# Router logits of a mixture-of-experts block with the weights loaded and the activations streamed

## The chip, the cores and the metric

The kernel runs on one core of a Trainium2 chip. The metric is the device time of one execution in microseconds (us); the median of three runs is given where there are several. The engines are named TensorE (PE in the profile, PEld for its weight loads), VectorE (DVE), ScalarE (ACT), GpSimd (POOL) and SyncE (SP, which issues most transfers).

## What is computed

A gated cross-attention block, then a gated mixture-of-experts block, over 8 x 112 = 896 tokens of 512 features. The part that matters here is the start of the second block:

```python
x2 = layernorm(x1)                                # 896 x 512
logits = einsum('td,ed->te', x2, gate_w)          # 8 experts
scores = sigmoid(logits)
_, idx = top_k(scores + router_bias, 2)
w = take_along_axis(scores, idx) / sum
out = sum over the two experts of w * expert(x2) + shared(x2)
x = x1 + tanh(g_ffn) * out
```

The two experts of a token are chosen by comparing scores, so the logits are computed to nearly float32 precision.

## The kernel before

**Number formats.** Wide products are made of two rounded halves: an operand is split into hi (rounded to the format float32r) and lo (the rest), and a product is three matmuls, hi by hi, lo by hi and hi by lo (`mm3`, L182 to L184 of the profile). ScalarE makes the hi halves by a copy, VectorE the lo halves by a subtraction. Matmuls on plain float32 stand in the profile as two passes each, transposes as one.

**The stage around the change** is `out_projection`, one block of the program between two barriers. The 896 tokens are NTT = 7 tiles of 128. It projects the attention's output with `wo` (16 heads, 48 matmuls of 128x512 a tile, `heads`), adds the residual (`x1`), normalises (`normalise`, VectorE with GpSimd for the root), transposes the normalised rows with TensorE (`x2t`, L1242), and keeps the turned rows as `x2t_hi` (ScalarE, L1174) and `x2t_lo` (VectorE, L1221). Tiles 0 and 1 are projected while the weights come in. Then a loop over n = 2 to 8 is written out on every engine, and in each step TensorE does `heads` of tile n (n up to 6), the transposes of tile n - 2, and the logits of tile n - 3 (from n = 3 on). So the logits of tiles 0 to 3 have projections around them, those of tiles 4 and 5 come in steps 7 and 8, when there is nothing left to project. There `keep_busy` puts ten dummy matmuls ahead of the last transposes (step 8) and five at the end of the block (L196). The logits of tile 6 are the first work of TensorE in the next block, `shared_and_experts`.

`logits` (L1021) makes for one tile eight float32 matmuls: the loaded operand is a 128x128 piece of x2t (hi, then lo, taken as plain float32), the streamed one the 128x8 piece of `gate_w`. The result, 128 tokens by 8 experts, adds up in columns t*8 of one PSUM bank (`lbank`, bank 4, called `lb` in the next block).

```python
parts = [(m, kt) for m in (x2h, x2l) for kt in range(KT)]
for n, (m, kt) in enumerate(parts):
    mm = nc.tensor.matmul(bank[:, t * E:(t + 1) * E], f32(m[:, kt, cols]), gate_w[:, kt, :], ...)
```

**Waits that matter.** The transposes of a tile wait until x2t_lo of the tile before has read the bank (`tl`) and for the normalised rows (`ln_x`). ScalarE stores the normalised rows to memory (`x2_rows`, L1176) behind each `x2t_hi`; VectorE writes that buffer again two tiles later. `o_hi` and `o_lo` split the attention's output of a tile two steps ahead; the first of these whole tiles, tile 2, is split on VectorE right behind `normalise(0)`.

**The next block.** ScalarE splits the first two tiles of the shared expert's up weights (`up_hi`, L1459), VectorE makes `up_lo` (L1562), and TensorE's first projection there waits for it. ScalarE then takes the sigmoid of all logits, VectorE picks the experts and works out slots, GpSimd scatters them to memory and gathers weights and rows for the experts.

Of the kernel before, what the change touches and what calls it, by code (L numbers as in the profile page):

```python
# [18 lines left out]
KT = DM // 128  # L19
# [69 lines left out]
def at(b, n):  # L89

    return bass.ds(b * n, n)
# [17 lines left out]
def f32(ap):  # L109
    return ap.bitcast(F32)  # L110


def build(nc, io, out):
    with ExitStack() as ctx:
# [3 lines left out]
        def const_sb(name, shape, dt=F32):  # L118
            return ctx.enter_context(nc.sbuf_tensor(name, shape, dt))
# [23 lines left out]
        with ExitStack() as attn:  # L143
# [13 lines left out]
            "xg": [const_sb(f"x_rows{i}", [128, DM]) for i in range(2)],  # L157
            "x2_out": [ctx.enter_context(nc.semaphore(f"x2_stored{i}")) for i in range(2)],
            "gate_w": const_sb("gate_w", [128, KT, E]),
            "bias": const_sb("router_bias", [128, E]),  # L160
            "rev": const_sb("reverse_index", [128, NTT, E]),
            "token": const_sb("token", [128, NTT]),
# [29 lines left out]
def keep_busy(nc, c, bank, n):  # L192


    for _ in range(n):
        nc.tensor.matmul(bank[:], c["identr"][:], c["identr"][:].unsqueeze(1).broadcast_to([128, 4, 128]), start=True, stop=True)  # L196
# [821 lines left out]
SMALL_LOADS = len(SMALL) + 2  # L1018


def logits(nc, bank, x2h, x2l, gate_w, t):  # L1021

    cols = slice(t * 128, (t + 1) * 128)
    parts = [(m, kt) for m in (x2h, x2l) for kt in range(KT)]
    for n, (m, kt) in enumerate(parts):
        mm = nc.tensor.matmul(bank[:, t * E:(t + 1) * E], f32(m[:, kt, cols]), gate_w[:, kt, :], start=n == 0, stop=n == len(parts) - 1)
    return mm


def gather_weights(nc, dst, src, routed, i):  # L1030
# [23 lines left out]
def out_projection(nc, io, scratch, banks, c, x1, x2h, x2l, wo, up, hidden, routed):  # L1054
# [4 lines left out]
    with ExitStack() as ctx:  # L1059
# [30 lines left out]
            "o_proj", "x1_set", "ln2_st", "ln2_mv", "ln2_ve", "ln2_r", "ln2_x"))  # L1090
        t_done, th, tl = sem("x2_psum"), sem("x2_his"), sem("x2_los")
        ybank, tbank, lbank = banks[0:2], banks[2], banks[4]

        def over_steps(eng, step):

# [7 lines left out]
        with nc.Block() as block:  # L1103
# [50 lines left out]
            @block.scalar  # L1154
            def _(act):
                def o_hi(t, par, k):
                    act.wait_ge(o_in[par], k * 16)
                    act.wait_ge(proj, t - 1)
                    nc.scalar.activation(oh[par][:], oraw[par], ACT.Copy).then_inc(ohi, 1)

                for n in range(NW):
                    act.wait_ge(w_in[n % 2], 16 * (n // 2 + 1))
                    nc.scalar.activation(woh[:, n * HW:(n + 1) * HW, :], wraw[n % 2], ACT.Copy).then_inc(whi, 1)
                    cols = slice(n * HW * 128, (n + 1) * HW * 128)
                    act.wait_ge(first_in[n], 32)
                    for t in range(2):
                        nc.scalar.activation(oh[t][:, cols], oraw[t][:, cols], ACT.Copy).then_inc(fhi, 1)
                o_hi(2, 0, 1)

                def step(n, par, k):  # L1170
                    if has(n, -1):
                        o_hi(n + 1, 1 - par, k + par)
                    act.wait_ge(t_done, n - 1)
                    nc.scalar.activation(x2h[:, :, at(n - 2, 128)], tbank[:, 0:KT * 128].rearrange("p (k l) -> p k l", k=KT), ACT.Copy).then_inc(th, 1)  # L1174
                    act.wait_ge(ln_x, n - 1)
                    act.dma_start(scratch["x2"][at(n - 2, 128), :], xn[par]).then_inc(rows_out[par], 16)  # L1176

                over_steps(act, step)

            @block.vector  # L1180
            def _(dve):
# [33 lines left out]
                def step(n, par, k):  # L1215
                    if has(n, -1):
                        o_lo(n + 1, 1 - par)
                    if has(n, 1):
                        normalise(n - 1, 1 - par, k - 1 + par)
                    dve.wait_ge(th, n - 1)  # L1220
                    nc.vector.tensor_tensor(x2l[:, :, at(n - 2, 128)], tbank[:, 0:KT * 128].rearrange("p (k l) -> p k l", k=KT),  # L1221
                                            f32(x2h[:, :, at(n - 2, 128)]), ALU.subtract).then_inc(tl, 1)

                normalise(0, 0, 0)
                o_lo(2, 0)
                over_steps(dve, step)

            @block.tensor
            def _(pe):
                def heads(t, par, first, last):  # L1230
                    for h in range(first, last):
                        cols = slice(h * 128, (h + 1) * 128)
                        mm = mm3(nc, ybank[par][:], oh[par][:, cols], ol[par][:, cols], woh[:, h, :], wol[:, h, :], h == 0, h == NH - 1)
                    if last == NH:
                        mm.then_inc(proj, 1)

                def x2t(t, par):
                    pe.wait_ge(ln_x, t + 1)
                    if not is_first(t):
                        pe.wait_ge(tl, t)  # L1240
                    for kt in range(KT):
                        mm = nc.tensor.transpose(tbank[:, kt * 128:(kt + 1) * 128], xn[par][:, kt * 128:(kt + 1) * 128], c["ident"][:])  # L1242
                    mm.then_inc(t_done, 1)

                keep_busy(nc, c, banks[7], 14)
                for n in range(NW):
                    pe.wait_ge(wlo, n + 1)
                    for t in range(2):
                        pe.wait_ge(flo, n * 2 + t + 1)
                        heads(t, t, n * HW, (n + 1) * HW)  # L1250

                def step(n, par, k):
                    if has(n, 0):
                        pe.wait_ge(olo, n - 1)
                        pe.wait_ge(x1_set, n - 1)
                        heads(n, par, 0, NH)
                    if not has(n, 1):
                        keep_busy(nc, c, banks[7], 10)
                    x2t(n - 2, par)
                    if n >= 3:  # L1260
                        pe.wait_ge(tl, n - 2)
                        pe.wait_ge(routed["small_in"], SMALL_LOADS * 16)
                        logits(nc, lbank, x2h, x2l, routed["gate_w"], n - 3)

                over_steps(pe, step)
                keep_busy(nc, c, banks[7], 5)


def shared_and_experts(nc, io, scratch, out, banks, c, x1, x2h, x2l, spare, up, hidden, routed, dense):
# [4 lines left out]
    with ExitStack() as ctx:  # L1274
# [52 lines left out]

        small_in, down_raw_in = routed["small_in"], sem("down_raw_in")
        uphi, uplo, dhi, dlo = sem("up_his"), sem("up_los"), sem("down_his"), sem("down_los")
        cleared, lgt, chain = sem("cleared"), sem("logits"), sem("router_step")  # L1330
        sigm, picked, counted, placed = sem("sigmoid"), sem("experts_picked"), sem("pairs_counted"), sem("slots_placed")
        emptied, scattered, table_in = sem("table_emptied"), [sem(f"table_scattered{i}") for i in range(TOPK)], sem("table_in")
        wset, xset = sem("weight_index_set"), sem("token_index_set")
# [36 lines left out]
        with nc.Block() as block:  # L1370
# [83 lines left out]
            def _(act):  # L1454
# [42 lines left out]
                    nc.scalar.activation(hh[t], hidden[:, :, t * 128:(t + 1) * 128], ACT.Copy).then_inc(shi, 1)  # L1497

                split(0)
                split(1)  # L1500
                act.wait_ge(lgt, 1)
                nc.scalar.activation(sc[:], lb[:, 0:NTT * E].rearrange("l (b e) -> l b e", b=NTT), ACT.Sigmoid).then_inc(sigm, 1)
# [245 lines left out]
            def _(pe):  # L1748
# [52 lines left out]
                    if last == NJ:  # L1801
                        mm.then_inc(d_done, 1)

                logits(nc, lb, x2h, x2l, routed["gate_w"], NTT - 1).then_inc(lgt, 1)
                for j in range(NJ):
                    pe.wait_ge(uplo, j + 1)
                    wh, wl = uph[j % 2], upl[j % 2]
# [91 lines left out]
```

## Time and profile before

| what | value |
|---|---|
| median of three runs | 916.65 us (916.26 to 918.11) |
| the profiled execution, its own time | 916.25 us |
| its span in the profile | 914.5 us |
| its mean granted TensorE clock | 0.986 of full speed |
| TensorE busy | 858.2 us, 94% |
| VectorE, ScalarE, GpSimd busy | 614.6, 472.5, 366.9 us |
| instructions | 13047 |

The profile shows one execution. Its span runs from the first to the last instruction; the execution's own time has 1.75 us around it. Times in rows are us from the span's start. Busy shares are means over stages with different limits; what a change is worth is read in its own stage. Matmuls are pipelined, so a row's duration overlaps the next; the distance between two starts is what one costs.

### The profile page before, as it was taken

To read this page: it belongs to the slowest core of one execution; us is meant where nothing else is said; L and a number is where in the kernel's file an instruction comes from. 1 tells how busy PE (TensorE), PEld (TensorE's weight loads), DVE (VectorE), ACT (ScalarE), POOL (GpSimd) and SP (SyncE) were. 2 spreads that over 40 slices of the span, in tenths; PEclk is the share of its full clock that TensorE was granted. 3 is DMA by queue.
4 is the path that set the end of the run, shared out by engine and by line. 5 is a ranking of instruction groups with operands and counts; after the bars stand their busy time and mean duration, and the time that the engine had idled before them with its cause. 6 is when DMAs were issued, how large, how long until landed. Compare 5 with 4: busy or idle time off the path is not lost. (4 is left out here: it accounts for less than half of the span.)

```text
span 914.5 us, 13047 instructions
## 1 busy us (share of the span) xinstructions
PE 858.2 (94%) x4405; PEld 727.5 (80%) x4405; DVE 614.6 (67%) x1220; ACT 472.5 (52%) x841; POOL 366.9 (40%) x436
## 2 busy tenths in 40 slices
PE   4899999799999999999999988899999799999998
PEld 3678886588888888888888876688889688999875
DVE  5888754476767767666677764533266388999965
ACT  2543224366566666666666764221132387888840
POOL 2658762344444353535353220000107535555323
PEclk9999999999999999999999999899999989999999
DMA  7134456221312112121300027544130624222336
GB/s 267 47 143 162 157 180 175 54 76 41 95 42 78 58 55 81 54 73 55 81 22 21 25 83 244 139 128 161 41 117 2 233 79 167 72 91 71 109 105 195
DMA packets 69985, 93.19 MB, mean 102 GB/s; under 512 B 30832, under 2 KB 45856, under 8 KB 67744
## 3 DMA queue, kind: packets, MB, share of 16 engines
q1 hardware_dynamic: 59488, 72.34, 25.1%
q0 software_dynamic: 9424, 18.18, 6.7%
q10 hardware_dynamic: 1008, 1.84, 0.5%
q8 instruction: 36, 0.59, 0.3%
q14 instruction: 29, 0.24, 0.1%
HBM read 102.58 MB, written 27.62 MB: 142 GB/s over the span
## 5 line engine op out<-in xcount | busy, mean ns | idle before, releaser
L741 POOL TENSOR_SCALAR probs<-probs,row_inv 112x487 f32<-112x487 f32 x128 | 86.9, 692 | 170.2 <-DVE row_inv L871 170.2
L807 ACT ACTIVATE probs<-bank,neg_bias,rq 112x487 f32<-112x487 f32 x128 | 97.1, 759 | 41.6 <-DVE neg_bias L887 39.5
L784 ACT ACTIVATE p_t_hi<-bank 125x448 fp32r<-125x448 f32 x128 | 69.8, 545 | 50.7 <-PE bank L962 50.7
L861 DVE TENSOR_TENSOR p_t_lo<-bank,p_t_hi 125x448 fp32r<-125x448 f32 x128 | 79.4, 620 | 17.7 <-ACT p_t_hi L784 15.1
L878 DVE CUSTOM_DVE_ANT_0 bank<-bank,mask 112x487 f32<-112x487 f32 x128 | 84.9, 664 | 4.3 <-PE bank L184 4.3
L962 PEld LDWEIGHTS bank<-ident,probs 112*125 112x125 f32 x512 | 75.6, 188 | 5.9
L182 PE MATMUL bank<-wctx_hi,ctx_t_hi 128*125 128x512 f32 x192 | 79.1, 412 | 1.0 <-DVE k_tok L829 0.7
L184 PE MATMUL bank<-wctx_hi,ctx_t_lo 128*125 128x512 f32 x192 | 75.6, 394 | 0.0
L183 PE MATMUL bank<-wctx_lo,ctx_t_hi 128*125 128x512 f32 x192 | 75.6, 394 | 0.0
L962 PE MATMUL bank<-ident,probs 112*125 112x112 f32 x512 | 75.2, 269 | 0.0
L182 PE MATMUL bank<-w_hi,xt_hi 128*128 128x512 f32 x168 | 68.4, 407 | 7.2 <-DVE w_lo L426 6.6
L1651 DVE TENSOR_TENSOR expert_up_lo<-expert_raw,expert_up_hi 128x1408 fp32r<-128x1408 f32 x42 | 67.8, 1615 | 9.4 <-ACT expert_up_hi L1466 9.4
L183 PE MATMUL bank<-w_lo,xt_hi 128*128 128x512 f32 x168 | 67.4, 401 | 0.0
L184 PE MATMUL bank<-w_hi,xt_lo 128*128 128x512 f32 x168 | 67.3, 401 | 0.0
L182 PE MATMUL bank<-expert_up_hi,xg_t_hi 128*128 128x352 f32 x168 | 57.3, 341 | 6.5 <-DVE xg_t_lo L1660 6.5
L1466 ACT ACTIVATE expert_up_hi<-expert_raw 128x1408 fp32r<-128x1408 f32 x42 | 57.9, 1378 | 8.6 <-DMA expert_raw<-in_wup,weight_index 8.6
L182 PE MATMUL bank<-k_t_hi,q_t_hi 128*112 128x488 f32 x128 | 54.4, 425 | 4.4 <-DVE q_t_lo L857 1.9
L333 POOL TENSOR_TENSOR q_out<-rope_a,rope_b 128x512 f32<-128x512 f32 x35 | 44.8, 1293 | 32.0 <-DVE rope_b L500 19.5
L182 PE MATMUL bank<-p_t_hi,v_tok_hi 125*128 125x448 f32 x128 | 50.7, 396 | 5.4 <-DVE p_t_lo L861 4.1
L183 PE MATMUL bank<-expert_up_lo,xg_t_hi 128*128 128x352 f32 x168 | 55.0, 327 | 0.0
L184 PE MATMUL bank<-expert_up_hi,xg_t_lo 128*128 128x352 f32 x168 | 54.9, 327 | 0.0
L408 ACT ACTIVATE sq<-bank 128x512 f32<-128x512 f32 x35 | 20.8, 597 | 63.9 <-PE bank L184 45.9
(226 smaller groups left out, 2299.9 us busy)
## 6 DMA issues: line engine op xcount, KB each, us to landing
wraw<-in_wqkv SPq DMA_DIRECT2D x8, 1024.0 KB, 5.3
q_roped<-q_out SPq DMA_DIRECT2D x28, 256.0 KB, 2.0
q_tok<-q_roped SPq DMA_DIRECT2D x8, 896.0 KB, 5.6
attn_t<-o_t SPq DMA_DIRECT2D x32, 224.0 KB, 2.4
ctx_raw<-in_ctxt SPq DMA_DIRECT2D x8, 750.0 KB, 4.7
expert_rows<-wo_raw SPq DMA_DIRECT2D x21, 256.0 KB, 2.0
expert_raw<-attn_t SPq DMA_DIRECT2D x3, 1024.0 KB, 6.2
up_raw<-in_sw SPq DMA_DIRECT2D x5, 512.0 KB, 5.2
```

Of the source, the lines that this page charges most:

```text
L182: nc.tensor.matmul(out, wh, xh, start=start, stop=False)
L183: nc.tensor.matmul(out, wh, xl, start=False, stop=False)
L184: return nc.tensor.matmul(out, wl, xh, start=False, stop=stop)
L333: nc.gpsimd.tensor_tensor(qo[buf][:], ra[buf][:], rb[buf][:], ALU.add).then_inc(roped, 1)
L741: nc.gpsimd.tensor_scalar(p[:, 0:NKEY], p[:, 0:NKEY], ri[:, col:col + 1], 1.0, ALU.mult, ALU.mult).then_inc(normed, 1)
L784: nc.scalar.activation(pT[g % 2][0][:, :, h * L:(h + 1) * L], pbank[h % 2][0:CR, 0:NKT * L].rearrange("r (t l) -> r t l", t=NKT), ACT.Copy ...
L807: nc.scalar.activation(Pm[(g % 2) * REP + h][:, 0:NKEY], sbank[h % 2][0:L, 0:NKEY], ACT.Exp, bias=nb[:, col:col + 1], scale=c["rq"][:, bas ...
L861: nc.vector.tensor_tensor(pT[g % 2][1][:, :, h * L:(h + 1) * L], pbank[h % 2][0:CR, 0:NKT * L].rearrange("r (t l) -> r t l", t=NKT), f32(p ...
L878: nc.vector.tensor_tensor_reduce(out=scores, in0=scores, in1=mask[:], scale=1.0, scalar=MASKED, op0=ALU.add, op1=ALU.max, accum_out=mx[:, ...
L962: mm = nc.tensor.transpose(pbank[h % 2][0:CR, t * L:(t + 1) * L], p[:, t * CR:(t + 1) * CR], c["ident"][0:L, 0:L])
L1466: nc.scalar.activation(wuh[i % 2][:, up_cols(p)], raw[i % 2][:, up_cols(p)], ACT.Copy).then_inc(eup_hi, 1)
L1651: V.tensor_tensor(wul[i % 2][:, cols], raw[i % 2][:, cols], f32(wuh[i % 2][:, cols]), ALU.subtract).then_inc(eup_lo, 1)
```

## The change

The two operands change places. A new tile `gate_hl` holds the hi and lo halves of the router weights side by side, 16 columns for each of the four pieces of 128 features. They are loaded, and the 128 tokens of x2t hi and lo are streamed, in float32r. The result is turned: 16 rows (8 of the hi weights, 8 of the lo weights) by 128 tokens, in a part of the same bank that alternates between two places. ScalarE copies it to SBUF (`turned`, in unused columns of the buffer `wo_raw`), and a small float32 matmul with a 16x8 matrix of two identities (`fold`) turns it back and adds the halves into the old place. That fold comes one step later, ahead of the next tile's logits; the fold of tile 5 is the last instruction of the block, behind the five dummies, and that of tile 6 follows its logits at once in the next block.

```diff
+def router_parts(spare):
+    turned = [spare[0:2 * E, 3, i * 128:(i + 1) * 128] for i in range(2)]
+    fold = spare[0:2 * E, 3, 384:384 + E]
+    return turned, fold
-def logits(nc, bank, x2h, x2l, gate_w, t):
+def turned_logits(nc, bank, x2h, x2l, gwhl, t):
     cols = slice(t * 128, (t + 1) * 128)
-    parts = [(m, kt) for m in (x2h, x2l) for kt in range(KT)]
+    out = bank[0:2 * E, 128 + (t % 2) * 128:256 + (t % 2) * 128]
+    parts = [(m, kt) for kt in range(KT) for m in (x2h, x2l)]
     for n, (m, kt) in enumerate(parts):
-        mm = nc.tensor.matmul(bank[:, t * E:(t + 1) * E], f32(m[:, kt, cols]), gate_w[:, kt, :], start=n == 0, stop=n == len(parts) - 1)
+        mm = nc.tensor.matmul(out, gwhl[:, kt, :], m[:, kt, cols], start=n == 0, stop=n == len(parts) - 1)
     return mm
+def fold_logits(nc, bank, turned, fold, t):
+    return nc.tensor.matmul(bank[:, t * E:(t + 1) * E], turned[t % 2], fold, start=True, stop=True)
...
 # out_projection, ScalarE, step n, behind x2t_hi and ahead of the store of x2 rows
+                    if n == 2:
+                        act.wait_ge(routed["small_in"], SMALL_LOADS * 16)
+                        nc.scalar.activation(gwhl[:, :, 0:E], routed["gate_w"][:], ACT.Copy).then_inc(gw_hi, 1)
+                    if n >= 3:
+                        act.wait_ge(lt_done, n - 2)
+                        if n >= 5:
+                            act.wait_ge(lg_done, n - 4)
+                        nc.scalar.activation(turned[(n - 3) % 2], lbank[...], ACT.Copy).then_inc(lt_read, 1)
...
 # out_projection, VectorE: in step 2 behind x2t_lo; and behind normalise(0)
+                    if n == 2:
+                        dve.wait_ge(gw_hi, 1)
+                        nc.vector.tensor_tensor(gwhl[:, :, E:], routed["gate_w"][:], f32(gwhl[:, :, 0:E]), ALU.subtract).then_inc(gw_lo, 1)
...
+                nc.vector.tensor_tensor(fold, c["ident"][0:2 * E, 0:E], c["ident"][0:2 * E, E:2 * E], ALU.add).then_inc(folds, 1)
...
 # out_projection, TensorE, step n, behind the transposes
+                    if n >= 4:
+                        folded(n - 4)
                     if n >= 3:
                         pe.wait_ge(tl, n - 2)
-                        pe.wait_ge(routed["small_in"], SMALL_LOADS * 16)
-                        logits(nc, lbank, x2h, x2l, routed["gate_w"], n - 3)
+                        pe.wait_ge(gw_lo, 1)
+                        if n >= 5:
+                            pe.wait_ge(lt_read, n - 4)
+                        turned_logits(nc, lbank, x2h, x2l, gwhl, n - 3).then_inc(lt_done, 1)
                 over_steps(pe, step)
                 keep_busy(nc, c, banks[7], 5)
+                folded(NTT - 2)
...
 # shared_and_experts, ScalarE and TensorE
                 split(0)
+                act.wait_ge(lt_done, 1)
+                nc.scalar.activation(turned[(NTT - 1) % 2], lb[...], ACT.Copy).then_inc(lt_read, 1)
                 split(1)
...
-                logits(nc, lb, x2h, x2l, routed["gate_w"], NTT - 1).then_inc(lgt, 1)
+                turned_logits(nc, lb, x2h, x2l, gwhl, NTT - 1).then_inc(lt_done, 1)
+                pe.wait_ge(lt_read, 1)
+                fold_logits(nc, lb, turned, fold, NTT - 1).then_inc(lgt, 1)
```

TensorE in a step of the loop with projections on both sides (tile 2; `ident,shared_hidden` are the transposes, `wo_hi,o_hi` the projections), before:

```order
L1242 MATMUL bank<-ident,shared_hidden 128x128 [waits x2_los,ln2_x]
L1242 MATMUL bank<-ident,shared_hidden 128x128 x3
L1026 MATMUL bank<-gate_w,x2t_hi 128x8 [waits small_in,x2_los]
L1026 MATMUL bank<-gate_w,x2t_hi 128x8 x3
L1026 MATMUL bank<-gate_w,x2t_lo 128x8 x4
L182 MATMUL bank<-wo_hi,o_hi 128x512 [waits x1_set,o_los]
```

and now (`wo_raw` is the fold, whose two operands lie in that buffer):

```order
L1271 MATMUL bank<-ident,shared_hidden 128x128 [waits x2_los,ln2_x]
L1271 MATMUL bank<-ident,shared_hidden 128x128 x3
L1042 MATMUL bank<-wo_raw 128x8 [waits logits_t_read,fold_set]
L1036 MATMUL bank<-x2t_hi,gate_w_hl 16x128 [waits logits_t_read,gate_w_lo,x2_los]
L1036 MATMUL bank<-x2t_lo,gate_w_hl 16x128
...
L183 MATMUL bank<-wo_hi,o_hi 128x512 [waits x1_set,o_los]
```

Eight matmuls with 8 streamed columns became eight with 128, hi and lo in turn, and the fold of the tile before stands ahead of them.

TensorE at the end of the block and the entry to the next (`identr` are the dummies, `up_hi` the shared expert), before:

```order
L196 MATMUL bank<-identr 128x512 x5
L1103 UNCONDITIONAL_BRANCH
L1747 UNCONDITIONAL_BRANCH [waits barrier_Pool_Activation_PE_DVE_SP_release]
L1026 MATMUL bank<-gate_w,x2t_hi 128x8 x4
L1026 MATMUL bank<-gate_w,x2t_lo 128x8 x4
L182 MATMUL bank<-x2t_hi,up_hi 128x448 [waits up_los]
```

and now:

```order
L197 MATMUL bank<-identr 128x512 x5
L1042 MATMUL bank<-wo_raw 128x8 [waits logits_t_read,fold_set]
L1120 UNCONDITIONAL_BRANCH
L1790 UNCONDITIONAL_BRANCH [waits barrier_Pool_Activation_PE_DVE_SP_release]
L1036 MATMUL bank<-x2t_hi,gate_w_hl 16x128
...
L1042 MATMUL bank<-wo_raw 128x8 [waits last_logits_t_read]
L183 MATMUL bank<-x2t_hi,up_hi 128x448 [waits up_los]
```

The fold of tile 5 stands behind the dummies and ahead of the barrier; that of tile 6 waits for ScalarE's copy ahead of the first projection.

ScalarE in the last step and behind the entry, now:

```order
L1191 ACTIVATE x2t_hi<-bank 128x4x128 [waits x2_psum]
L1199 ACTIVATE wo_raw<-bank 16x128 [waits logits_folded,logits_t]
L1201 DMA x_rows<-shared_hidden 128x512 [waits ln2_x]
L1120 UNCONDITIONAL_BRANCH
L1494 UNCONDITIONAL_BRANCH [waits barrier_Pool_Activation_PE_DVE_SP_release]
L1500 ACTIVATE up_hi<-up_raw 128x1024 [waits up_in0]
L1542 ACTIVATE wo_raw<-bank 16x128 [waits last_logits_t]
L1500 ACTIVATE up_hi<-up_raw 128x1024 [waits up_in1]
```

The copy of a tile's turned logits stands between its x2t_hi and the store of the rows, and that of tile 6 between the two up_hi.

## Rows read from the trace of the kernel before

**Rows 1.** The page's first part: busy time of each engine, share, instructions.

```profile
PE 858.2 (94%) x4405; PEld 727.5 (80%) x4405; DVE 614.6 (67%) x1220; ACT 472.5 (52%) x841; POOL 366.9 (40%) x436
```

**Rows 2.** Timeline of TensorE, one tile: start, us, line, instruction, count.

```profile
624.80 0.60 PE L1242 MATMUL bank<-ident,shared_hidden 128*128 128x128 f32 x4
625.24 0.96 PE L1026 MATMUL bank<-gate_w,x2t_hi 128*128 128x8 f32 x8
...
626.94 0.48 PE L182 MATMUL bank<-wo_hi,o_hi 128*128 128x512 f32 x1
627.26 0.40 PE L183 MATMUL bank<-wo_lo,o_hi 128*128 128x512 f32 x1
...
637.71 0.39 PE L184 MATMUL bank<-wo_hi,o_lo 128*128 128x512 f32 x1
```

**Rows 3.** Waits in the output projection: total us, times, longest.

```profile
ACT x2t_hi L1174 <- PE bank L1242: 59.3, 7, 12.5
```

**Rows 4.** Timeline of TensorE, last steps and entry to the next block.

```profile
651.07 0.60 PE L1242 MATMUL bank<-ident,shared_hidden 128*128 128x128 f32 x4
...
653.21 0.63 PE L1242 MATMUL bank<-ident,shared_hidden 128*128 128x128 f32 x4
...
655.39 2.54 PE L196 MATMUL bank<-identr 128*128 128x512 f32 x10
657.76 0.60 PE L1242 MATMUL bank<-ident,shared_hidden 128*128 128x128 f32 x4
...
659.91 1.41 PE L196 MATMUL bank<-identr 128*128 128x512 f32 x5
661.61 1.03 PE L1026 MATMUL bank<-gate_w,x2t_hi 128*128 128x8 f32 x8 [0.30 <-PEq L1103]
...
663.96 0.66 PE L182 MATMUL bank<-x2t_hi,up_hi 128*128 128x448 f32 x1 [0.42 <-DVE up_lo L1562]
```

**Rows 5.** Timelines of VectorE and ScalarE around the same stretch, idle time and releaser.

```profile
584.21 2.29 DVE L1185 TENSOR_TENSOR o_lo<-expert_raw,o_hi 128x2048 fp32r<-128x2048 f32 x1 [0.56 <-ACT o_hi L1159]
...
652.35 0.69 DVE L1221 TENSOR_TENSOR x2t_lo<-bank,x2t_hi 128x512 fp32r<-128x512 f32 x1
...
656.38 0.68 DVE L1221 TENSOR_TENSOR x2t_lo<-bank,x2t_hi 128x512 fp32r<-128x512 f32 x1
...
662.68 2.36 DVE L1562 TENSOR_TENSOR up_lo<-up_raw,up_hi 128x1024 fp32r<-128x1024 f32 x2 [2.96 <-ACT up_hi L1459]
...
661.59 2.00 ACT L1459 ACTIVATE up_hi<-up_raw 128x1024 fp32r<-128x1024 f32 x2 [2.59 <-PEq L1103]
...
667.94 2.34 ACT L1504 ACTIVATE down_hi<-expert_raw 128x2560 fp32r<-128x2560 f32 x1 [2.82 <-DMA expert_raw<-in_sw2t]
```

**Rows 6.** Stretches: us, busy (instructions) of each engine, granted clock, DMA share, GB/s.

```profile
664.00:667.40 3.40, 3.40 (x9) 3.02 (x10) 2.97 (x11) 1.11 (x2) 0.00 (x0) 0.51 1.04 392
667.60:715.00 47.40, 47.40 (x237) 43.83 (x236) 24.32 (x77) 12.41 (x16) 17.44 (x15) 1.00 0.16 54
```

**Rows 7.** Timeline of TensorE, the first expert's 24 matmuls, first and last.

```profile
722.94 0.32 PE L182 MATMUL bank<-expert_up_hi,xg_t_hi 128*128 128x352 f32 x1
...
726.63 0.32 PE L184 MATMUL bank<-expert_up_hi,xg_t_lo 128*128 128x352 f32 x1
```

**Rows 8.** Timeline of TensorE, shared down projection: around three 64-row matmuls.

```profile
886.50 0.40 PE L184 MATMUL bank<-down_hi,expert_up_lo 128*128 128x512 f32 x1
886.82 0.50 PE L182 MATMUL bank<-down_hi,expert_up_hi 64*128 64x512 f32 x1
...
887.73 0.50 PE L182 MATMUL bank<-down_hi,expert_up_hi 128*128 128x512 f32 x1
888.06 0.40 PE L183 MATMUL bank<-down_lo,expert_up_hi 128*128 128x512 f32 x1
```

**Rows 9.** DMA issues of the stage: issuer, count, KB each, median us to landing.

```profile
x_rows<-shared_hidden ACTq DMA_DIRECT2D x7, 256.0 KB, 2.0
```

More of the change, by code:

```diff
@@ L159, in build @@
             "gate_w": const_sb("gate_w", [128, KT, E]),
+            "gate_hl": const_sb("gate_w_hl", [128, KT, 2 * E], F32R),
             "bias": const_sb("router_bias", [128, E]),
@@ L1092, in out_projection @@
         ybank, tbank, lbank = banks[0:2], banks[2], banks[4]
+        gwhl, (turned, fold) = routed["gate_hl"], router_parts(wo["raw"])
+        gw_hi, gw_lo, folds, lt_done, lt_read, lg_done = (sem(n) for n in ("gate_w_hi", "gate_w_lo", "fold_set", "logits_t", "logits_t_read", "logits_folded"))
         def over_steps(eng, step):
@@ L1174, in step @@
                     nc.scalar.activation(x2h[:, :, at(n - 2, 128)], tbank[:, 0:KT * 128].rearrange("p (k l) -> p k l", k=KT), ACT.Copy).then_inc(th, 1)
+                    if n == 2:
[5 more added lines that the diff above has]
+                            act.wait_ge(lg_done, n - 4)
+                        nc.scalar.activation(turned[(n - 3) % 2], lbank[0:2 * E, 128 + (n - 3) % 2 * 128:256 + (n - 3) % 2 * 128], ACT.Copy).then_inc(lt_read, 1)
                     act.wait_ge(ln_x, n - 1)
@@ L1250, in _, with folded @@
                         heads(t, t, n * HW, (n + 1) * HW)
+                def folded(t):
+                    pe.wait_ge(folds, 1)
+                    pe.wait_ge(lt_read, t + 1)
+                    fold_logits(nc, lbank, turned, fold, t).then_inc(lg_done, 1)
                 def step(n, par, k):
@@ L1329, in shared_and_experts @@
         uphi, uplo, dhi, dlo = sem("up_his"), sem("up_los"), sem("down_his"), sem("down_los")
+        gwhl, (turned, fold) = routed["gate_hl"], router_parts(spare)
         cleared, lgt, chain = sem("cleared"), sem("logits"), sem("router_step")
+        lt_done, lt_read = sem("last_logits_t"), sem("last_logits_t_read")
         sigm, picked, counted, placed = sem("sigmoid"), sem("experts_picked"), sem("pairs_counted"), sem("slots_placed")
@@ L1499, in _ @@
                 split(0)
+                act.wait_ge(lt_done, 1)
+                nc.scalar.activation(turned[(NTT - 1) % 2], lb[0:2 * E, 128 + (NTT - 1) % 2 * 128:256 + (NTT - 1) % 2 * 128], ACT.Copy).then_inc(lt_read, 1)
                 split(1)
```

## The prediction

> **What bounds the kernel now.** I read the page first: TensorE is busy 858.2 of 914.5 us, 94% [rows 1], so time taken off TensorE counts unless another engine is about to make it wait. Next the timeline of TensorE in the output projection, where six of the seven tiles get their logits: the 48 projection matmuls of a tile, 626.94 to 637.71, follow one another every 0.227 us ((637.71 - 627.26)/46), the transposes and logits stand ahead of them, and no row has an idle time [rows 2]. The waits confirm it: ScalarE spends 59.3 us waiting for the seven groups of transposes of x2 [rows 3]. While there are projections left, this stage goes at TensorE's pace.
>
> That ends at 651.07. From there TensorE has only transposes, logits and dummy matmuls [rows 4], and VectorE nearly sets the pace: x2t_lo of tile 4 ends at 652.35 + 0.69 = 653.04, just ahead of the transposes at 653.21 that need its bank; x2t_lo of tile 5 ends at 657.06, 0.7 us ahead of those at 657.76 [rows 4, 5]. The block ends when TensorE's last dummy does; the next block enters at 661.61. Its first projection waits until 663.96 for up_lo, which waits for up_hi [rows 4, 5]. After that TensorE is busy without a break up to 715 [rows 6], so what the stage gains moves everything behind it: the router's chain too starts from that entry.
>
> **Removed.** A tile's logits are 16 passes, a load of 128 columns and 8 streamed ones each: 625.24 to 626.94 is 1.70 us, 0.106 a pass. The first projection after them is followed at 0.32 instead of 0.227, 0.09 more [rows 2]. So 1.79 us a tile.
>
> **Added on TensorE.** Eight matmuls that load 16 columns and stream 128 in the rounded format, and from tile 1 on one fold of the tile before.
>
> - Pitch p of the streamed matmuls. The trace has none so narrow. 512 columns come every 0.227 us [rows 2], 352 every 0.160 ((726.63 - 722.94)/23) [rows 7]: 0.00042 a column, so 0.067 at 128. Ends: 0.058 if it fell in proportion from 352, and 0.227 if a narrow one were no cheaper than 512 columns. I take 0.067, as both rows lie on a line of columns plus a small constant. The Trainium skill, TensorE: Matmul & The Clock Gate, Back-to-back issue gap, speaks against this: it states about 81 ns for a load and matmul pair at 128 columns. By it the gain below would be 1.6 us instead of 2.2. It also states about 131 ns at 512, where this trace has 227, so I stay with the rows.
> - The fold has 128 loaded and 8 streamed columns, two passes: 0.21 us by the old logits.
> - Changing the part of the array in use. The nearest rows are the 64-row matmuls of the shared down projection: the five steps from 886.50 to 888.06, in and out again, take 1.56 us where five of 0.227 would take 1.14 [rows 8]. That is 0.2 us per change. The fold contracts 16 rows, the streamed logits write 16 partitions; I charge 0.2 for each of three changes: into the fold, on to the logits, and back. What the rows do not show is a change by output width alone. The other end is nothing for it, which would raise the gain by 0.9 us (0.31 at tile 0, 0.11 twice, 0.2 twice before dummies). The Trainium skill, TensorEngine Tiling (Array Packing), Key Properties, states that changing the tiling mode, and not just the tile, drains TensorE. By that rule the sum is 2.2, without it 3.1; rows 8 agree with it where they can.
>
> **Sum.** Steps with projections behind: tile 0 costs 0.4 + 8p, tiles 1 and 2 cost 0.41 + 0.4 + 8p each. Against 3 x 1.79 that gains 3.35 - 24p = 1.74 us.
>
> The last steps, on the old clock: fold and logits after 651.50 end at 652.65, but the transposes of tile 5 still wait for x2t_lo at 653.04, say 653.12 instead of 653.21. Cutting those logits by 0.56 us thus buys 0.09; VectorE is late next. Then 0.44, fold 0.41, logits 0.74 and ten dummies (0.2 + 2.37) put tile 6's transposes at 657.28 instead of 657.76; x2t_lo of tile 5, 657.06, is no obstacle. Then 0.44, 0.41, 0.74, five dummies 0.2 + 1.14, and the fold of tile 5 that now stands behind them, 0.41: 660.62. The old end of the dummies was 659.91 + 1.14 = 661.05. Gain 0.43, in general 1.51 - 16p.
>
> Tile 6, behind the entry: its logits end 0.74 us in; ScalarE copies the 16 rows behind its first up_hi, about 1.07 + 0.3 us in; the fold ends near 1.9. The projection waits for up_lo until 2.35 anyway, so this costs nothing, with 0.4 us of cover. ScalarE's scores come perhaps 0.5 us later; it then idles 2.82 us for the down weights [rows 5], so that is covered too.
>
> Total: 4.86 - 40p = 2.2 us.
>
> **Edits at nothing.** On ScalarE the copy of each tile stands between x2t_hi and the store of x2 rows, and waits for the logits about 1 us; the o_hi behind it is held as long, against 59.3 us of waiting there [rows 3]. The store of tile 4, issued near 652.9 and landing 2.0 us later [rows 9], is there before VectorE overwrites the buffer just ahead of 656.38. Building the fold matrix, one small VectorE instruction, stands ahead of the first o_lo of a whole tile, for which TensorE does wait; VectorE idles 0.56 us there for o_hi [rows 5], so it fits. Splitting gate_w takes one small instruction on ScalarE and one on VectorE in step 2, where ScalarE is soon waiting for transposes again [rows 3]. SP's and POOL's queues are unchanged. Each new TensorE wait is on a copy one step old, except the fold behind the last dummies, whose 1.3 us cover the copy (ready about 0.3 us after the logits), and tile 6's above.
>
> The profiled execution took 916.25 us, 914.5 of it span; the median shown is 916.65. Minus 2.2: 914.05 on the profiled one, **914.5** on the median.
>
> **Rivals.**
>
> 1. The slow stretch goes (0.20). From 664.00 to 667.40 the granted clock is 0.51, the 1.2 GHz level, and nine projections take its 3.40 us, 0.378 each, where 237 matmuls later take 47.40, 0.200 each [rows 6]: 9 x 0.178 = 1.6 us. Ahead of it lies the thin patch around the entry: dummies to 661.05, then eight-column logits and a wait. The change streams 128 columns eight times there. If TensorE then keeps 2.4 GHz, VectorE's chain is PE-paced there, so it counts in full: 912.9. Against it: the entry and the wait for up_lo stay.
> 2. A middling pitch (0.22): p between 0.076 and 0.122, as in the 0.11 of the float32 transposes (0.44 for four [rows 2]). At 0.11 the gain is 0.5: 916.2. The skill's figure above lies in this case.
> 3. Narrow rounded matmuls are dear (0.15), the slower side. Break-even is p = 0.122. At 0.227, the width of 512 columns, the logits of tile 3 end at 653.93, the transposes of tile 5 slip 1.0 us further, tile 6's logits use up their cover by 0.5: 4.86 - 9.08 - 1.5 = -5.7, 922.4. For it: not one such matmul below 352 columns is in the trace. Against it: pitch follows width at 352 and 512.
> 4. No effect at the end (0.05). TensorE later waits on the router's chain of stores and gathers; if something there were not timed from the entry, the 2.2 us would be waited away: 916.65. All of it that I found starts from the entry, so this is small.
>
> **Numbers.** Forecast 0.38, rivals 0.20, 0.22, 0.15, 0.05. A measurement of this kernel tells about 0.2%, 1.8 us, from no change. Faster by more: most of the forecast's case (0.33, its gain is only just over) and 0.19 of rival 1, 0.52. Slower: rival 3 and 0.03 of rival 2 with larger changes of mode, 0.18. The rest, 0.30, is within. The range goes from 912.3 (rival 1 with somewhat cheaper changes of mode) to 918.5 (p of about 0.17), which leaves out most of rival 3 and little else. Faster and within 0.2% hold most of the chance; the forecast's own range is 913.7 to 915.0 (p of 0.058 with tile 0's and one more change free, to p of 0.081).
>
> **What would show it.** Streamed logits every 0.06 to 0.08 us and 0.2 us at each change; the step of a tile with a fold shorter by 0.45; tile 5's transposes released by x2t_lo; the entry 2.2 us earlier; the wait for up_lo unchanged at 2.35 after it. The prediction is wrong if p is above 0.12, if the projections show waits for o_lo or for the copies, or if the clock around the entry differs.

## The result and the profile after

The change takes 913.23 us in the median of five runs (911.01 to 915.28), against 916.65 (915.37 to 918.62) of the kernel before in the same set: a ratio of 0.9955 with a 95% interval of 0.9939 to 0.9971, so 2.7 to 5.6 us faster. A second set gave 912.03 against 916.33, 0.9952 (0.9937 to 0.9967). 914.5 was predicted; the sign and the place were right, the size of the gain was not: 2.2 us forecast, about 4 measured.

The profiled execution was the slowest of its five, 915.28 us with a span of 913.5. So the spans (914.5 before) say little, and I read distances between marks instead: the starts of the transposes of a tile, of the first instruction behind the entry, and of the first projection there. The page's engine line answers to [rows 1]:

```profile
PE 855.4 (94%) x4363; PEld 722.2 (79%) x4363; DVE 614.9 (67%) x1222; ACT 474.3 (52%) x849; POOL 367.1 (40%) x436
```

The timeline of TensorE in the output projection, tile 0's transposes to those of tile 3, answers to [rows 2]. Behind tile 1's come the logits of tile 0, which have no fold ahead of them, and a tile later the fold of tile 0 and the logits of tile 1:

```profile
603.58 0.60 PE L1271 MATMUL bank<-ident,shared_hidden 128*128 128x128 f32 x4
...
614.93 0.60 PE L1271 MATMUL bank<-ident,shared_hidden 128*128 128x128 f32 x4
615.29 0.30 PE L1036 MATMUL bank<-x2t_hi,gate_w_hl 128*16 128x128 f32 x1
615.43 0.22 PE L1036 MATMUL bank<-x2t_lo,gate_w_hl 128*16 128x128 f32 x1
...
615.79 0.22 PE L1036 MATMUL bank<-x2t_lo,gate_w_hl 128*16 128x128 f32 x1
615.85 0.45 PE L183 MATMUL bank<-wo_hi,o_hi 128*128 128x512 f32 x1
...
626.85 0.60 PE L1271 MATMUL bank<-ident,shared_hidden 128*128 128x128 f32 x4
627.38 0.38 PE L1042 MATMUL bank<-wo_raw 16*128 16x8 f32 x2
627.70 0.23 PE L1036 MATMUL bank<-x2t_hi,gate_w_hl 128*16 128x128 f32 x1
...
628.13 0.22 PE L1036 MATMUL bank<-x2t_lo,gate_w_hl 128*16 128x128 f32 x1
628.19 0.45 PE L183 MATMUL bank<-wo_hi,o_hi 128*128 128x512 f32 x1
...
639.19 0.60 PE L1271 MATMUL bank<-ident,shared_hidden 128*128 128x128 f32 x4
```

The transposes of tiles 0 and 1 before:

```profile
600.32 0.60 PE L1242 MATMUL bank<-ident,shared_hidden 128*128 128x128 f32 x4
...
611.67 0.60 PE L1242 MATMUL bank<-ident,shared_hidden 128*128 128x128 f32 x4
```

Streamed matmuls start every 0.06 us ((615.79 - 615.43)/6). From transposes to transposes a tile without fold takes 626.85 - 614.93 = 11.92 us, one with fold 12.34. Before, a tile with logits took 13.13 (611.67 to 624.80, the next start being in [rows 2]), and in both kernels the step from tile 0's to tile 1's, which holds no logits, takes 11.35 (603.58 to 614.93, and 600.32 to 611.67 before). So a tile's logits cost 1.78 us before, 0.57 now, and 0.99 with a fold: a fold is 0.42. The streamed matmuls themselves are 0.49 of the 0.57.

The tail, the same timeline from tile 4's transposes on, answers to [rows 4]:

```profile
651.53 0.60 PE L1271 MATMUL bank<-ident,shared_hidden 128*128 128x128 f32 x4
...
653.65 0.63 PE L1271 MATMUL bank<-ident,shared_hidden 128*128 128x128 f32 x4 [0.62 <-DVE x2t_lo L1246]
...
655.01 2.55 PE L197 MATMUL bank<-identr 128*128 128x512 f32 x10
657.67 0.63 PE L1271 MATMUL bank<-ident,shared_hidden 128*128 128x128 f32 x4
...
659.03 1.38 PE L197 MATMUL bank<-identr 128*128 128x512 f32 x5
660.34 0.38 PE L1042 MATMUL bank<-wo_raw 16*128 16x8 f32 x2
661.05 0.22 PE L1036 MATMUL bank<-x2t_hi,gate_w_hl 128*16 128x128 f32 x1 [0.32 <-PEq L1120]
...
662.29 0.38 PE L1042 MATMUL bank<-wo_raw 16*128 16x8 f32 x2 [0.61 <-ACT wo_raw L1542]
663.40 0.47 PE L183 MATMUL bank<-x2t_hi,up_hi 128*128 128x448 f32 x1 [0.72 <-DVE up_lo L1605]
```

VectorE's x2t_lo of tile 5, from the timeline of VectorE, answers to the third row of [rows 5]:

```profile
656.84 0.69 DVE L1246 TENSOR_TENSOR x2t_lo<-bank,x2t_hi 128x512 fp32r<-128x512 f32 x1
```

From tile 4's transposes to the entry of the next block (661.05) it is 9.52 us, 10.54 before; the first projection still comes 2.35 after the entry, and it is up_lo that it waits for. Tile 5's transposes wait 0.62 us for x2t_lo, 2.12 after tile 4's (2.14 before). Those of tile 6 stand right behind the end of x2t_lo of tile 5 (657.53).

| in the profile, us | before | after |
|---|---|---|
| transposes of tile 1 to tile 4 | 39.40 | 36.60 |
| transposes of tile 4 to the entry | 10.54 | 9.52 |
| entry to the first projection | 2.35 | 2.35 |
| tile 1's transposes to the first projection | 52.29 | 48.47 |
| tile 1's transposes to the end | 302.83 | 298.57 |

The gain is 3.82 us at the first projection, 4.26 at the end. Where the last 0.44 comes from, behind the first projection, is not shown. Up to tile 1's transposes TensorE does the same work in both, but the profile after comes there 3.26 us later, 614.93 against 611.67. That has to be explained before single runs can be read.

### The profile page after: what moved, and what is told of

Its sections match the earlier page's. It is cut to its first block and busy times, and to the rows that moved or that the text cites. A ratio compares the mean times of both kernels' runs of the same rounds, so it can differ in the third digit from the quotient of the medians.

```text
span 913.5 us, 12983 instructions
## 1 busy us (share of the span) xinstructions
PE 855.4 (94%) x4363; PEld 722.2 (79%) x4363; DVE 614.9 (67%) x1222; ACT 474.3 (52%) x849; POOL 367.1 (40%) x436
```

## The experiments

**The change once more, and what runs differ by.** The same kernel, for a second profile.

> The changed kernel once more, for a second profile. Theory A (the gain is TensorE's time for the logits, carried one for one): from the transposes of tile 1 to those of tile 4 36.6 us as in the first profile (39.40 before), from there to the entry of the next block 9.5 (10.54 before), the whole 3.3 to 3.9 us under the kernel before. Rival B (the gain is a clock that happened to be better elsewhere): the two stretches repeat, but the whole comes out within 1 us of before in this set.

36.60 and 9.51 us again, and 48.46 from tile 1's transposes to the first projection. The gain in the median is 4.3, somewhat over the 3.3 to 3.9 expected. Rival B falls: the whole is 4.3 us under the kernel before, not within 1, and the marks repeat to 0.01 us. What does not repeat is the time ahead of them, 612.92 here. The granted clock by stretches says why; first the profile of the result, then the second one (columns: width, busy us and instructions of TensorE, granted clock, DMA share, GB/s):

```profile
22.00:32.00 10.00, 7.65 (x31) 0.83 0.00 0
162.00:177.00 15.00, 9.88 (x40) 0.77 0.10 32
555.00:575.00 20.00, 14.82 (x58) 0.91 0.91 291
584.00:598.00 14.00, 10.83 (x35) 0.76 0.39 100
655.00:672.00 17.00, 15.23 (x78) 0.90 0.50 180
```

```profile
22.00:32.00 10.00, 8.15 (x39) 1.00 0.06 24
162.00:177.00 15.00, 9.42 (x42) 0.89 0.12 35
555.00:575.00 20.00, 16.47 (x65) 0.91 0.90 288
584.00:598.00 14.00, 10.36 (x33) 0.76 0.55 155
655.00:672.00 17.00, 15.24 (x78) 0.90 0.48 164
```

The clock is lost in equal pieces: 10 x 0.17 = 1.7 us, 15 x 0.23 = 3.4, 20 x 0.09 = 1.8, 14 x 0.24 = 3.4. Each is one or two stretches at 0.5, the 1.2 GHz level, that cost 1.7 us of clock each, like the one of [rows 6]. In the profile of the result they stand around waits of TensorE of 2.35, 3.07, 2.88 and 3.17 us. The first profile has six ahead of tile 1's transposes, the second four: the pair at 162 to 177 is a single one there, and that at 22 to 32 is missing. Over all thirteen profiles of this case:

| slow stretches ahead of tile 1's transposes | where these start, us |
|---|---|
| 3 | 610.24, 610.19, 610.37, 610.90 |
| 4 | 611.67 (before), 612.92, 612.82, 612.73, 611.89 |
| 5 | 614.97 (before again), 613.69 |
| 6 | 614.93 (after), 614.20 |

So the marks spread over almost 5 us ahead of any logits, and the number of slow stretches carries most of that, though not all: with four of them they differ by 1.25 us, and the kernel before with five stands where the change does with six. A single time can't rank two versions here; the distances between marks can.

**The tiles apart.** Streamed logits for tiles 0 to 2 and the old ones for the rest, and the other way round:

```diff
+STREAMED = (0, 1, 2)        # the other run: (3, 4, 5, 6)
...
-    if n >= 3:
+    if n >= 3 and n - 3 not in STREAMED:
+        pe.wait_ge(tl, n - 2)
+        logits(nc, lbank, x2h, x2l, routed["gate_w"], n - 3)
+    elif n >= 3:
...
```

> Streamed logits for tiles 0 to 2 only; tiles 3 to 6 get the old ones. Theory A: the stretch from the transposes of tile 1 to those of tile 4 keeps its 36.6 us; from there to the entry about 10.9 (10.54 of before, and 0.4 for the fold of tile 2 that falls into it). Rival C (what the tail gains is set by the clock or by VectorE's phase there, not by the tail's own logits): the tail takes 9.5 as in the change.

> The old logits for tiles 0 to 2, streamed ones for tiles 3 to 6. Theory A: 39.4 us from the transposes of tile 1 to those of tile 4, as before; then about 9.1 to 9.5 to the entry (no fold of tile 2 in it, and VectorE's x2t_lo of tile 5 is what the transposes of tile 6 wait for). Rival C: the tail goes back to 10.5.

With the first three, the stretch of tiles 1 to 4 takes 36.60 us; with the last four 39.40. In the tail the last four give 9.53, as in the change. The first three missed my 10.9: 12.65 to the entry. This is the timeline of TensorE there:

```profile
650.80 0.60 PE L1284 MATMUL bank<-ident,shared_hidden 128*128 128x128 f32 x4
...
653.45 0.63 PE L1284 MATMUL bank<-ident,shared_hidden 128*128 128x128 f32 x4
...
655.63 3.91 PE L197 MATMUL bank<-identr 128*128 128x512 f32 x10
659.34 0.86 PE L1284 MATMUL bank<-ident,shared_hidden 128*128 128x128 f32 x4
...
663.45 1.03 PE L1048 MATMUL bank<-gate_w,x2t_hi 128*128 128x8 f32 x8 [0.30 <-PEq L1132]
```

The fold of tile 2 accounts for 0.5 (2.65 from transposes to transposes, 2.14 before). The ten dummies then take 3.71 us instead of 2.37 [rows 4], and the transposes behind them 0.70 instead of 0.44: a slow stretch (granted clock 0.57 from 656 to 660), which no other run has at this place. Without its 1.6 us the tail would be 11.05. So it is not the 9.5 of rival C, and each group of tiles carries its own part of the gain.

**Padding.** The split weights get zeros up to 128 loaded columns and the fold 128 rows, so that TensorE's whole array is in use throughout.

```diff
-            "gate_hl": const_sb("gate_w_hl", [128, KT, 2 * E], F32R),
+            "gate_hl": const_sb("gate_w_hl", [128, KT, 128], F32R),
...
-    turned = [spare[0:2 * E, 3, i * 128:(i + 1) * 128] for i in range(2)]
-    fold = spare[0:2 * E, 3, 384:384 + E]
+    turned = [spare[:, 3, i * 128:(i + 1) * 128] for i in range(2)]
+    fold = spare[:, 3, 384:384 + E]
...
```

> The split weights padded with zeros to 128 loaded columns, and a fold of 128 rows, so that TensorE's whole array is in use in every matmul. My prediction charged 0.2 us for each change of the part in use. If a change by output width costs nothing and the fold's change by rows about 0.1 (Theory A, as read from the profile of the change): a tile without fold takes 11.92 us plus 8 times what the wider load adds to the pitch of 0.061, and a tile with fold 0.1 to 0.2 less than 12.34 plus the same. If the change by width does cost something that was hidden there (Rival D): a tile without fold gets shorter than 11.92 by more than 0.1. Pitch: 0.061 to 0.067 if it follows the streamed columns alone, up to 0.106 if the load of 128 columns sets it, as in the old logits.

The pitch went to 0.11 us. Its timeline of TensorE in the step without fold:

```profile
610.19 0.60 PE L1273 MATMUL bank<-ident,shared_hidden 128*128 128x128 f32 x4
610.55 0.31 PE L1036 MATMUL bank<-x2t_hi,gate_w_hl 128*128 128x128 f32 x1
610.69 0.27 PE L1036 MATMUL bank<-x2t_lo,gate_w_hl 128*128 128x128 f32 x1
...
611.36 0.27 PE L1036 MATMUL bank<-x2t_lo,gate_w_hl 128*128 128x128 f32 x1
```

(611.36 - 610.69)/6 = 0.112, with the same 128 streamed columns. So in a series of such short matmuls 128 loaded columns hold the pitch at 0.11, as in the old logits (0.106 a pass, with 8 streamed), and with 16 it falls to 0.06. What sets the 0.06 that is left is not shown: no run streams another width past 16 loaded columns. The step takes 12.24, 0.89 over the 11.35 without logits, just eight pitches; the narrow one's 0.57 holds 0.08 over its eight. For the change by output width, there and back, I had charged 0.4. Not even the 0.08 is its price, by the starts: it stands at the first of the eight, which is followed at 0.14 (615.29 to 615.43), and in the padded run, where the width does not change, the first is followed at 0.14 as well. A tile with fold takes 12.45, so the 128-row fold costs 0.2 instead of 0.42.

The padded run also parts the gain. It loads 128 columns as the old logits do, but makes eight passes where they make sixteen. So of the 1.21 us that tile 0 saves (1.78 to 0.57), 0.89 come with half the passes and 0.32 with loading 16 columns. The old order of the operands, with both halves of the weights streamed side by side in the rounded format, would also have eight passes; no run tries it, so how much of the 0.89 needs the exchange is not shown.

The Trainium skill, TensorE: Matmul & The Clock Gate, LDWEIGHTS, has the load take 1/1.2 ns a loaded column, whatever the rows. By it 128 columns take 107 ns, as an estimate; the padded run agrees with its 0.112 us. The figure of the Trainium skill that the prediction weighed (same title, Back-to-back issue gap), 81 ns for a pair at 128 columns, fits neither run; the distances measured decide, and they differ by what is loaded.

**The fold alone with 128 rows.**

> Only the fold uses all 128 rows (the matrix has zeros in the rows that nothing is written to); the streamed logits keep their 16 loaded columns. Theory A, by the padded run: the fold's changes of rows cost 0.2 us in all, so a tile with fold takes 12.13 to 12.15 instead of 12.34, one without 11.92 still. Rival D (the 0.2 saved by padding came from the streamed logits' columns instead): 12.34 stays.

Here the logits keep their 16 columns. Tiles with fold take 12.03 and 12.02, that without 11.92:

```profile
624.74 0.60 PE L1271 MATMUL bank<-ident,shared_hidden 128*128 128x128 f32 x4
625.18 0.29 PE L1042 MATMUL bank<-wo_raw 128*128 128x8 f32 x2
625.32 0.22 PE L1036 MATMUL bank<-x2t_hi,gate_w_hl 128*16 128x128 f32 x1
625.38 0.22 PE L1036 MATMUL bank<-x2t_lo,gate_w_hl 128*16 128x128 f32 x1
```

The transposes are followed by the fold after 0.44 us (0.53 in the change) and the fold by the logits after 0.14 (0.32). A fold costs 0.11 in this form: 0.31 us of the 0.42 came from using 16 of the rows, even more than the 0.2 expected. So rival D falls. Here TensorE goes from a fold of 128 output columns to logits of 16, and the first of these is followed at 0.06 at once: again no price for the width. The same adding, with zeros in the fold matrix for the unused rows, is a gain of 0.3 us a tile.

**The streamed matmuls five times over.**

```diff
-    for n, (m, kt) in enumerate(parts):
+    for n, (m, kt) in [p for _ in range(5) for p in enumerate(parts)]:
         mm = nc.tensor.matmul(out, gwhl[:, kt, :], m[:, kt, cols], start=n == 0, stop=n == len(parts) - 1)
```

> Each tile's eight streamed matmuls are issued five times over, the last time giving the result: 32 more of 0.061 us, 1.95 us a tile. Theory A (this time lies on the path that sets the end, one for one): 36.6 + 3 x 1.95 = 42.5 us from the transposes of tile 1 to those of tile 4; in the tail the waits of TensorE for x2t_lo (0.6 us twice) absorb part, so some 4.6 us more there; behind the entry 1.95 less the 0.7 us of waiting for up_lo, 1.2; together 11.7 us more than the change at equal numbers of slow-clock stretches (each is worth 1.7). Rival E (something off TensorE takes over, so that the 3.8 us saved in the trace are only partly worth their size): under 8 us.

42.36 us for tiles 1 to 4 (42.5 expected), and 17.45 from there to the first projection, 5.6 over the change (4.6 + 1.2 expected). That is 59.81 from tile 1's transposes to the first projection, 11.34 more:

```profile
610.37 0.60 PE L1271 MATMUL bank<-ident,shared_hidden 128*128 128x128 f32 x4
...
652.73 0.60 PE L1271 MATMUL bank<-ident,shared_hidden 128*128 128x128 f32 x4
...
670.18 0.47 PE L183 MATMUL bank<-x2t_hi,up_hi 128*128 128x448 f32 x1
```

The time: 921.47, a ratio of 1.0062 (1.0038 to 1.0085), 1.1% over the change's 0.9952 (0.9937 to 0.9967), 10 us. These intervals leave room for rival E's 8 us; the trace does not. From the first projection to the end this profile takes 247.4 us, and the five others without a slow stretch behind the entry take 247.3 to 249.1 (250.1 and 250.5 in the change's two, which have one). So no part of the 11.34 is seen to be taken back behind the first projection, and time added to the logits is paid in full up to there. That the 1.3 missing in the medians is one slow stretch is likely, but not shown.

**Without the five dummies.**

```diff
                 over_steps(pe, step)
-                keep_busy(nc, c, banks[7], 5)
                 folded(NTT - 2)
```

> The five dummy matmuls at the end of the block are left out. Theory A: the fold of tile 5 then waits for ScalarE's copy, about 0.6 us behind its logits, so the entry comes 0.7 us earlier at most. Rival F (the dummies keep the clock): with a longer idle piece of TensorE at the entry a slow-clock stretch of 3.4 us stays or comes behind it, 1.7 us of loss; without it the 0.7 us are kept.

Rival F. The first projection comes 47.73 after tile 1's transposes, 0.73 earlier, but two slow stretches in one piece lie there (granted clock 0.53 from 658 to 665.1) where the change has one: 12 projections at 0.37 instead of 9. In the timeline the clock falls among the streamed logits of tile 6, which TensorE enters after waits of 0.45 and 0.32 us, and starts 0.06 apart become 0.10:

```profile
658.23 0.22 PE L1036 MATMUL bank<-x2t_hi,gate_w_hl 128*16 128x128 f32 x1
...
658.60 0.31 PE L1036 MATMUL bank<-x2t_lo,gate_w_hl 128*16 128x128 f32 x1
...
660.46 0.74 PE L183 MATMUL bank<-x2t_hi,up_hi 128*128 128x448 f32 x1 [0.51 <-DVE up_lo L1604]
...
665.10 0.43 PE L183 MATMUL bank<-x2t_hi,up_hi 128*128 128x448 f32 x1
```

The thirteenth projection, the first at full clock again, comes 52.37 after tile 1's transposes, 52.50 in the change. So 0.13 of the 0.73 is left there; the longer slow stretch eats the gain and no more. The run took 912.74 us. One profile doesn't show that it is so each time, as the stretch behind the entry comes and goes in other versions too.

**All folds late.** Each tile gets its own place for the copied rows, tile 6's streamed logits another bank, and all seven folds stand behind tile 6's logits, in TensorE's wait for up_lo.

```diff
-                    if n >= 4:
-                        folded(n - 4)
...
                 turned_logits(nc, banks[5], x2h, x2l, gwhl, NTT - 1).then_inc(lt_done, 1)
+                for t in range(NTT - 1):
+                    fold_logits(nc, lb, turned, fold, t)
                 pe.wait_ge(lt_read, 1)
...
```

> All seven folds stand behind tile 6's streamed logits, in TensorE's wait for up_lo; each tile has its own place for the copied rows. Theory A: steps without fold take 11.92, so 35.76 us instead of 36.60 from the transposes of tile 1 to those of tile 4; the tail loses the fold in front of the entry, about 0.7 us; seven folds of 0.1 to 0.2 us end near 2.3 us after the entry, so the first projection stays at 2.35 or slips up to 0.3. Together 1.2 to 1.5 us under the change at equal numbers of slow stretches. Rival E: under 0.5 us.

Tiles 1 to 4 take 35.76 us, and the first projection comes 46.86 after tile 1's transposes, 1.60 less than in the change (1.2 to 1.5 expected). The seven folds take 1.72 us there, 0.25 each instead of 0.42, as one follows another, and end where up_lo does:

```profile
656.97 1.72 PE L1042 MATMUL bank<-wo_raw 16*128 16x8 f32 x14
658.75 0.47 PE L183 MATMUL bank<-x2t_hi,up_hi 128*128 128x448 f32 x1
```

908.0 us, a ratio of 0.9902 (0.987 to 0.9935). By the medians that is over 4 us under the change's ratios, where the marks give 1.60; the intervals are too wide to settle the difference. In the trace some of it lies behind the first projection: from there to the end it takes 248.1 us, 250.1 and 250.5 in the change's two. The slow stretch behind the entry is absent here, but the second profile of this version, below, has it and takes 247.6. So the cause of that part stays open.

**Late folds and two banks for the transposes.**

```diff
-                    if not is_first(t):
-                        pe.wait_ge(tl, t)
+                    if not is_first(t, 2):
+                        pe.wait_ge(tl, t - 1)
                     for kt in range(KT):
-                        mm = nc.tensor.transpose(tbank[:, ...
+                        mm = nc.tensor.transpose(tbanks[t % 2][:, ...
...
```

> The late folds of the run before, and beside them the transposes take two banks in turn and VectorE's wait for them is one step looser, so that TensorE's transposes of tiles 5 and 6 no longer wait for x2t_lo of the tile just before. Theory A (what is left of the tail's cut stops at VectorE's bank): the transposes of tile 5 come right behind the logits of tile 3, 1.0 us earlier, those of tile 6 some 0.6 earlier, the entry 0.5 to 0.6; together 0.6 us under the late folds at equal numbers of slow stretches. Rival G (VectorE's own work sets the tail, not the bank: its normalise of tile 6 ends no earlier): the transposes of tile 6 and the entry stay where they were, 908.0.

> The late folds again beside it, on the same chip, as that run's other side: 1.2 to 1.5 us under the change at equal numbers of slow stretches, so 907.5 to 911, and a profile whose transposes of tile 1 move with the number of slow stretches ahead of them alone (605 us and 1.7 for each, as in the other runs).

> The kernel before once more, for a second profile of it: 39.4 us from the transposes of tile 1 to those of tile 4, 10.5 from there to the entry, whatever the clock did ahead of them; the transposes of tile 1 at 605 us and 1.7 for each slow stretch ahead of them.

Tile 5's transposes now stand 0.92 behind tile 4's instead of 2.11, tile 6's 5.44 instead of 6.14, and the first projection comes 46.31 after tile 1's transposes, 0.55 less than with late folds alone. So the bank did hold them, and rival G falls in what it forecast. In one part it holds: VectorE's normalise of tile 6 ends no earlier, 5.39 us after tile 4's transposes in both versions, and tile 6's transposes now wait for that:

```profile
652.10 0.66 PE L1269 MATMUL bank<-ident,shared_hidden 128*128 128x128 f32 x4 [0.43 <-DVE shared_hidden L1236]
```

This version takes 907.94 us, a ratio of 0.991 (0.9889 to 0.993); the late folds beside it 909.26, 0.9922 (0.99 to 0.9943). All three ratios lie under the change's two, though the change was not run beside them. The interval with two banks is clear of the change's two (0.9937 and up), that of the late folds in this set just overlaps them. The 0.55 us between the two versions stands in the trace; the times can't tell them apart. The kernel before, profiled again, repeats 39.40 and 52.28, in an execution of 920.25 us with five slow stretches ahead. Its mark, 614.97, misses the 613.5 that I expected from their number by 1.5: the count of slow stretches does not place a mark by itself.

## Why the prediction was right in sign, and where it missed

- **TensorE bounds the stage, and what it saves reaches the end.** Right, by the marks (2.80 us over three tiles) and, up to the first projection, by the run with five times the matmuls. Behind it the thirteen profiles differ by up to 3.9 us (247.3 to 251.2 to the end), more than the slow stretch behind the entry explains.
- **Pitch.** 0.067 forecast, 0.06 measured: 8 matmuls, 0.05 us a tile. The number is right in part by luck: the working, a line through widths of 512 and 352 columns, took streamed columns alone to set it. With 128 loaded columns it would have been 0.11, the prediction's second rival, and the padded run shows that; the working had no term for what is loaded.
- **Changes of the part of the array in use.** The term that failed: 0.2 us for each of three. For the changes by output width the starts show no price, where I had charged 0.4 for going in and out; of it, 0.08 is left for the first streamed matmul behind the transposes, and the padded run has that delay without a change of width. By rows, around the fold, it is 0.31, about as charged. But I had counted the fold's two passes at 0.21, and the padded one costs 0.11 in all ahead of 16-column logits. For tile 0 that is 0.57 instead of 0.94; for a tile with fold 0.99 instead of 1.35. Over three tiles the gain is 2.80 and not 1.74. The other end that I had kept, nothing for a change by width, gave 3.1 in all and was nearer. The 64-row matmuls of [rows 8] change rows; I had carried their price to a change of width, which they do not show. The Trainium skill, TensorEngine Tiling (Array Packing), Key Properties, lets TensorE drain at a change of the tiling mode: here 0.31 us shows around the 16-row fold and nothing at the 16-column logits. Whether the 0.31 is such a drain no run shows.
- **The tail.** 0.43 forecast, 1.02 measured, and the entry 9.52 after tile 4's transposes. Of the 0.6 missed, 0.26 is a slip: I let the old block end 1.14 after 659.91, where the entry's own row, 661.61 less its 0.30 of waiting, says 1.40, as the last dummy runs out. Then 0.28 is the same cheaper changes, behind tile 6's transposes, and 0.07 their earlier start. There x2t_lo of tile 5, which I had called no obstacle, has become one: it ends 6.00 us after tile 4's transposes (5.99 before). With the late folds TensorE is done earlier, waits 0.57 for it, and the transposes stand 6.13 behind as in the change (6.14). "VectorE is late next" held for tile 5's transposes as written.
- **Tile 6 and the entry.** As forecast: fold covered, wait for up_lo 2.35 after the entry, with 0.72 of it left.
- **ScalarE.** I had let the copy wait about 1 us for the logits; it is 0.30, and nothing showed at the projections. The fold matrix fitted ahead of o_lo, 0.15 us at 587.25.
- **Rival 1**, the slow stretch behind the entry going away, did not happen in either profile of the change. But this is no property of the code alone: the late folds have it in one profile and not in the other. What decides it stays open.
- **Total.** The trace has 3.82 us at the first projection where I said 2.2. The measured 3.4 and 4.3 in two sets lie around that. 914.5 was thus 1.3 to 2.5 us too slow. It lies inside the range, but the gain was forecast at little over half its size in the trace.

## What to carry over

Count the passes first: eight in place of sixteen made 0.89 of the 1.21 us that the first tile saves. Then, when a matmul has a thin operand, try loading the thin one: in this series of short matmuls the pitch was 0.06 us with 16 loaded columns and 0.11 with 128. Fill the rows of a tiny helper matmul with zeros to the full 128 (0.11 instead of 0.42 us here), or gather such helpers in a wait that is there anyway (1.60 us here). And compare marks inside the profile before comparing single times, when the granted clock can fall in some runs and not in others.

## What the runs showed of the hardware

Slow-clock stretches cost 1.7 us of clock or twice that, three to six times 1.7 in the first 615 us, around waits of TensorE and not at the same places in each run; a double one came where the dummies were taken away, in the one profile of that. A fold contracting 16 rows among 128-row matmuls cost 0.31 us more than one padded to 128. A series with 16 output columns showed no price for the change of width: its first matmul was followed at 0.14 us behind the transposes with 16 columns and with 128, and at 0.06 behind a padded fold.
